# Reordering the prologue and the graph-attention tail of a fused graph-transformer kernel, with bfloat16 one-hot tables

## What was changed

Five things change together. (1) The four one-hot tables are built from bfloat16 operands and laid out with the eight edges of a partition innermost; a bfloat16 copy of the iota is made first of all on VectorE, and GpSimd makes the iota before its other constants. (2) In the prologue VectorE, ScalarE and TensorE take the same steps in another order: conversions are cut in halves (chunks 2, 3, 5, 7, 9, 10) and the mix softmax and the scores of the first head stand between the halves; TensorE takes small steps in the middle of a chunk (`between`), and four `keep_busy` products go. (3) In the tail the ELU of the last head stands between the halves of chunk 29, and the conversion of chunk 30 ahead of `o_hi(8)`. (4) The projection bias opens banks 0 and 1 before chunk 28 instead of being added after chunk 31. (5) Chunks 32 and 33 get their low parts in halves around the residual and the layer norm, and the counts of `keep_busy` products there change.

```diff
@@ -60,6 +60,7 @@
 BIG = -1e30
 SPREAD = (5, 4, 7)
 HALVED = (0, 1, 2, 3, 5, 7)
+LO_HALVED = HALVED + (FFN0, FFN0 + 1)
 BLOCK = [(j, P * i) for j, n in enumerate((4, 2, 4, 2, 4)) for i in range(n)] + [(1, 0), (1, P)]
 
 
@@ -140,7 +141,8 @@
         wkb = gz[:, 384:384 + D]
         zt1, ATs, dg = gz[:, 0:P], gz[:, P:2 * P], gz[:, 2 * P:3 * P]
         hsf = hsb[:].rearrange("p a n -> p (a n)")
-        by_t = lambda t: t.bitcast(BF16).rearrange("p (t n) -> p t n", t=8)
+        by_t = lambda t: t.bitcast(BF16).rearrange("p (n t) -> p n t", t=8)
+        iota16, e16 = by_t(gqm[:, 0:512]), stat[:, 144:160].bitcast(BF16)
         soh = [by_t(hsf[:, 0:512]), by_t(hsf[:, 512:1024])]
         doh = [by_t(hsf[:, 1024:1536]), by_t(yb[:, 0:512])]
         asb = [hsf[:, 0:FB], hsf[:, FB:2 * FB]]
@@ -299,7 +301,7 @@
 
         def onehot_of(a):
 
-            return (iota[:].unsqueeze(1).broadcast_to([P, 8, P]), edg[:, a:a + 8].unsqueeze(2).broadcast_to([P, 8, P]))
+            return (iota16, e16[:, a:a + 8].unsqueeze(1).broadcast_to([P, P, 8]))
 
         def wait(eng, s, v):
 
@@ -393,12 +395,12 @@
         @block.gpsimd
         def _(pool):
             ch = Chain(pool, pool_chain)
+            nc.gpsimd.iota(iota[:], pattern=[[1, P]], base=0, channel_multiplier=0,
+                           allow_small_or_imprecise_dtypes=True).then_inc(consts, 1)
             ch.link(nc.gpsimd.memset(ident[:], 0.0))
             nc.gpsimd.affine_select(out=ident[:], in_=ident[:], compare_op=ALU.not_equal, fill=1.0, base=0,
                                     pattern=[[-1, P]], channel_multiplier=1).then_inc(consts, 1)
             nc.gpsimd.memset(ones[:], 1.0).then_inc(consts, 1)
-            nc.gpsimd.iota(iota[:], pattern=[[1, P]], base=0, channel_multiplier=0,
-                           allow_small_or_imprecise_dtypes=True).then_inc(consts, 1)
             ch.link(nc.gpsimd.memset(mhalf, -0.5))
 
             nc.gpsimd.memset(brow[96:97, :], 0.0).then_inc(consts, 1)
@@ -519,25 +521,28 @@
             his(4)
             qkv_copy(2, 2)
             hi_halves(5)
+            qkv_copy(3, 3)
             mix_softmax(2)
-            qkv_copy(3, 3)
             his(6)
+            hi_half(7, 0)
+            qkv_copy(4, 7)
             act.wait_ge(mix_pe, 2)
             copy(mixa, ps[:, 5, 256:268], mix_act)
-            qkv_copy(4, 7)
-            hi_halves(7)
+            hi_half(7, 1)
             h_copy(0, 0, 0, used, 6)
             his(8)
             h_copy(0, 0, 1, used, 7)
+            his(9)
             hT_copy(0)
             mix_softmax(6)
-            his(9)
             act.wait_ge(mix_pe, 5)
             copy(mixa, ps[:, 5, 256:268], mix_act)
             h_copy(1, 1, 0, used, 8)
+            act.wait_ge(landed[10 % R], landed_at(10))
+            nc.scalar.activation(whi[:, 10 % S, halves2[0]], raw[:, 10 % R, halves2[0]], ACT.Copy)
             soft_exp(1)
-            his(10)
             h_copy(1, 1, 1, used, 9)
+            copy(whi[:, 10 % S, halves2[1]], raw[:, 10 % R, halves2[1]], hi_ready)
             AT_copy(1)
             hT_copy(1)
             elu_exp(1)
@@ -573,8 +578,8 @@
             AT_copy(8)
             his(29)
             elu_exp(8)
+            his(30)
             o_hi(8, 1, o6_used)
-            his(30)
             his(31)
             act.wait_ge(g_out, 1)
             copy(hsb[:, 0, 0:HALF], ps[:, 5, 0:HALF], g_copied)
@@ -778,14 +783,25 @@
                 V.tensor_tensor(xres[:].rearrange("p (a n) -> p a n", a=2), ps[:, b0:b0 + 2, 0:HALF],
                                 xres[:].rearrange("p (a n) -> p a n", a=2), ALU.add).then_inc(bias_added, 1)
 
+            dve.wait_ge(consts, 1)
+            link(V.tensor_copy(iota16, iota[:].unsqueeze(2).broadcast_to([P, P, 8])))
             dve.wait_ge(x_in, 16)
             stats_half(0)
             link(stats_half(1))
             layernorm(1)
 
+            def lo_part(c, half):
+
+                dve.wait_ge(hi_ready, c + 1)
+                a = slice(half * (SLOT // 2), (half + 1) * (SLOT // 2))
+                return V.tensor_tensor(wlo[:, c % S, a], raw[:, c % R, a], whi[:, c % S, a].bitcast(F32), ALU.subtract)
+
             def lo_half(c, half):
 
-                dve.wait_ge(hi_ready if half else first_hi, c + 1 if half else HALVED.index(c) + 1)
+                if c in HALVED and not half:
+                    dve.wait_ge(first_hi, HALVED.index(c) + 1)
+                else:
+                    dve.wait_ge(hi_ready, c + 1)
                 a = slice(half * (SLOT // 2), (half + 1) * (SLOT // 2))
                 V.tensor_tensor(wlo[:, c % S, a], raw[:, c % R, a], whi[:, c % S, a].bitcast(F32),
                                 ALU.subtract).then_inc(lo_ready if half else first_lo, 1)
@@ -799,15 +815,17 @@
             xT_lo(1)
             lo_half(0, 1)
             lo_halves(1)
+            lo_half(2, 0)
             dve.wait_ge(edges_in, 32)
             dve.wait_ge(consts, 4)
-            link(V.tensor_copy(edg, edg.bitcast(I32)))
+            link(V.tensor_copy(e16, edg.bitcast(I32)))
             for i in range(2):
                 V.tensor_tensor(soh[i], *onehot_of(8 * i), ALU.is_equal).then_inc(onehots, 1)
-            lo_halves(2)
+            lo_half(2, 1)
+            lo_half(3, 0)
             for i in range(2):
                 V.tensor_tensor(doh[i], *onehot_of(16 + 8 * i), ALU.is_equal).then_inc(onehots, 1)
-            lo_halves(3)
+            lo_half(3, 1)
 
             def head_scores():
 
@@ -837,23 +855,27 @@
             dve.wait_ge(qkv_copied, 2)
             link(V.tensor_tensor(xn[:], qkv[:, 0:D], pa[:, 0:D], ALU.mult))
             head_scores()
+            los(4)
             dve.wait_ge(count_out, 1)
             V.tensor_tensor(cnt[:], ps[:, 4, 0:P], ident[:], ALU.add).then_inc(cnt_ready, 1)
+            mix_max(1)
+            lo_half(5, 0)
             dve.wait_ge(cnt_ready, 1)
-            los(4)
-            mix_max(1)
             mix_norm(1)
-            lo_halves(5)
+            lo_half(5, 1)
             link(mix_weigh(2, qkv[:, 0:D]))
             dve.wait_ge(wk_in, 16)
             V.tensor_tensor(xn[:], xn[:], wkb, ALU.mult).then_inc(mix_dve, 1)
             los(6)
-            lo_halves(7)
+            lo_half(7, 0)
             dve.wait_ge(qkv_copied, 4)
             dve.wait_ge(mix_pe, 3)
             link(V.tensor_tensor(halves(xn[:]), ps[:, 5:7, 0:HALF], halves(qkv[:, D:2 * D]), ALU.mult))
             head_scores()
+            lo_half(7, 1)
+            mix_max(4)
             los(8)
+            mix_norm(3)
             V.tensor_scalar(cneg[:], cnt[:], 0.5, BIG, ALU.is_lt, ALU.mult)
             dve.wait_ge(small_in, 16)
             V.tensor_tensor(pick[:], ident[0:112, 0:48], ident[0:112, 64:112], ALU.add)
@@ -892,17 +914,16 @@
                 V.scalar_tensor_tensor(oTl[:], yb[:], -1.0, oTh[:].bitcast(F32), ALU.add, ALU.subtract).then_inc(oTl_ready, 1)
 
             alpha_diag(0)
-            mix_max(4)
-            mix_norm(3)
-            los(9)
+            lo_part(9, 0)
             scores(1, ps[:, 4, P:2 * P], zt1, al[:, 1:2])
             mix_weigh(4, qkv[:, D:2 * D]).then_inc(mix_dve, 1)
             weights(1, zt1)
-            los(10)
+            lo_part(9, 1).then_inc(lo_ready, 1)
             dve.wait_ge(mix_pe, 6)
             dve.wait_ge(qkv_copied, 5)
             V.tensor_tensor(halves(qkv[:, 2 * D:3 * D]), ps[:, 5:7, 0:HALF], halves(qkv[:, 2 * D:3 * D]),
                             ALU.mult).then_inc(mix_dve, 1)
+            los(10)
             elu(1)
             o_lo(1)
             alpha_diag(1)
@@ -940,8 +961,9 @@
             V.tensor_tensor(xTl[:].rearrange("p b n -> p (b n)")[:, 512:768], ps[:, 1, 0:256],
                             xTh[:].rearrange("p b n -> p (b n)")[:, 512:768].bitcast(F32), ALU.subtract).then_inc(mix_dve, 1)
             los(28)
-            los(29)
+            lo_part(29, 0)
             elu(8)
+            lo_part(29, 1).then_inc(lo_ready, 1)
             o_lo(8)
             los(30)
             los(31)
@@ -962,12 +984,13 @@
             V.tensor_scalar(dg, ident[:], al[:, 0:1], None, ALU.mult).then_inc(diag_ready, 1)
             scores(9, ps[:, 4, P:2 * P], zt1, al[:, 1:2])
             weights(9, zt1)
-            los(32)
+            lo_half(FFN0, 0)
 
             residual(0, F_out, 1)
             layernorm(2)
             xT_lo(2)
-            los(33)
+            lo_half(FFN0, 1)
+            lo_halves(FFN0 + 1)
             los(34)
 
 
@@ -1209,12 +1232,14 @@
                         ins = nc.tensor.transpose(ps[:, 2 + half, (b % 3) * P:(b % 3 + 1) * P], src[:, b * P:(b + 1) * P], ident[:])
                     ins.then_inc(xT_out, 1)
 
-            def halves_up(c, n, bank, ln=0):
+            def halves_up(c, n, bank, ln=0, between=None):
 
                 for t in range(KD):
-                    if c in HALVED and t == 0:
-                        pe.wait_ge(first_lo, HALVED.index(c) + 1)
```

(29 more changed lines are left out.)

## The computation

```python
def layer0(x, src, dst):                    # x: 128 x 768 after a layer norm
    src, dst = with_self_loops(src, dst)    # 2048 edges + 128
    h = elu(gat_conv(x, src, dst, W1, a_src1, a_dst1, b1, heads=8, out_ch=768))
    g = gat_conv(h, src, dst, W2, a_src2, a_dst2, b2, heads=1, out_ch=768)

    q, k, v = split(x @ Wqkv.T)             # 12 heads of 64
    alpha = softmax(q . w_q * SCALE)        # over the nodes
    p = (sum_n alpha * q) * k
    beta = softmax(p . w_k * SCALE)
    u = (sum_n beta * k) * v
    return g + u @ Wp.T + bp + q            # then residual, layer norm, router, experts

def gat_conv(x, src, dst, W, a_src, a_dst, b, heads, out_ch):
    h = x @ W
    e = leaky_relu(alpha_src[src] + alpha_dst[dst], 0.2)
    alpha = segment_softmax(e, dst)
    return segment_sum(h[src] * alpha, dst) + b
```

## Baseline

| | before |
| --- | --- |
| median of 3 runs | 662.32 us |
| profiled execution, its time | 664.53 us |
| profiled execution, its span | 662.6 us |
| TensorE matmul (PE) busy | 636.5 us, 96% |
| VectorE (DVE) busy | 531.9 us, 80% |
| ScalarE (ACT) busy | 422.2 us, 64% |
| mean granted TensorE clock | 0.992 |
| DMA | 196.49 MB, mean 297 GB/s |

### Profiler output for the unedited kernel

The page is one execution under the profiler, slowest core; times in us unless marked ns, Lnnn a source line. Parts: engine busy times, 40 slices in busy tenths (PEclk is TensorE's granted clock), DMA queues, the critical chain, the costliest instruction groups (busy, mean ns, idle before and its releaser), DMA issues.

```text
span 662.6 us, 9642 instructions
## 1 busy us (share of the span) xinstructions
PE 636.5 (96%) x3671; PEld 543.2 (82%) x3671; DVE 531.9 (80%) x492; ACT 422.2 (64%) x344; POOL 7.6 (1%) x17
## 2 busy tenths in 40 slices
PE   7887999999989999999999999999999999999997
PEld 5676899999977888888888888888888887995664
DVE  6986887777778988888898898888888985666764
ACT  6754777775655867677766777676777661361463
POOL 1000000000000000000000000000000000010000
PEclk9997999999999999999999999999999999999899
DMA  9998566686385799999999999999999995565000
GB/s 351 416 428 339 192 265 261 273 321 231 138 338 221 290 376 346 373 369 355 366 361 371 370 352 366 369 354 365 372 341 379 354 399 216 186 235 196 1 1 25
DMA packets 20766, 196.49 MB, mean 297 GB/s; under 512 B 2565, under 2 KB 2949, under 8 KB 6154
## 3 DMA queue, kind: packets, MB, share of 16 engines
q1 hardware_dynamic: 20746, 196.21, 76.9%
HBM read 195.80 MB, written 0.39 MB: 296 GB/s over the span
## 4 chain that ended last, share of the span: by engine, by line
PE 74%; DVE 13%; ACT 7%; issue 3%; DMA 2%; POOL 0%; SPq 0%; ACTq 0%
PE ps L1184 19%; PE ps L1186 19%; PE ps L1185 19%; ACT whi L432 4%; DVE wlo L732 4%; DVE wlo L790 3%; PE ps L1496 3%; DMA raw<-stream_d 2%; PE ps L1292 2%; PE ps L1431 2%; PE ps L1603 2%; PE ps L1611 1%; PE ps L1620 1%; PE ps L1239 1%; PE ps L1303 1%
## 5 line engine op out<-in xcount | busy, mean ns | idle before, releaser
L732 DVE TENSOR_TENSOR wlo<-raw,whi 128x3072 fp32r<-128x3072 f32 (+1 forms) x107 | 352.5, 3296 | 57.5 <-ACT whi L432 56.9
L432 ACT ACTIVATE whi<-raw 128x3072 fp32r<-128x3072 f32 (+1 forms) x107 | 291.3, 2725 | 58.4 <-PE ps L1186 58.4
L1184 PE MATMUL ps<-whi,xTh 128*128 128x512 f32 (+2 forms) x470 | 182.8, 389 | 4.0 <-DVE wlo L732 1.7
L1185 PE MATMUL ps<-wlo,xTh 128*128 128x512 f32 (+2 forms) x470 | 178.0, 379 | 0.0
L1186 PE MATMUL ps<-whi,xTl 128*128 128x512 f32 (+2 forms) x470 | 178.0, 379 | 0.0
L1184 PEld LDWEIGHTS ps<-whi,xTh 128*128 128x128 f32 x470 | 88.4, 188 | 21.5 <-DVE wlo L732 2.4
L1184 PE MATMUL ps<-whi,oTh 128*128 128x384 f32 x304 | 103.5, 340 | 2.5 <-DVE oTl L892 2.0
L1186 PEld LDWEIGHTS ps<-whi,xTl 128*128 128x128 f32 x470 | 88.2, 188 | 18.1
L1185 PE MATMUL ps<-wlo,oTh 128*128 128x384 f32 x304 | 102.1, 336 | 0.0
L1186 PE MATMUL ps<-whi,oTl 128*128 128x384 f32 x304 | 102.1, 336 | 0.0
L1185 PEld LDWEIGHTS ps<-wlo,xTh 128*128 128x128 f32 x470 | 88.3, 188 | 15.3
(11 more groups left out here) (264 smaller groups left out, 542.6 us busy)
## 6 DMA issues: line engine op xcount, KB each, us to landing
raw<-stream_d SPq DMA_DIRECT2D x111, 1536.0 KB, 8.3
raw<-stream_d SPq DMA_DIRECT2D x18, 768.0 KB, 12.1
raw<-stream_d SPq DMA_DIRECT2D x1, 1472.5 KB, 6.2
raw<-stream_d SPq DMA_DIRECT2D x1, 1280.0 KB, 7.1
qkv<-w_d SPq DMA_DIRECT2D x1, 1024.0 KB, 7.8
pa<-ga_d SPq DMA_DIRECT2D x1, 512.0 KB, 8.7
qkv<-wsm_d SPq DMA_DIRECT2D x1, 512.0 KB, 9.5
xres<-x_in_d SPq DMA_DIRECT2D x1, 384.0 KB, 2.9
```

Source lines behind the costliest of these rows:

```text
L432: nc.scalar.activation(whi[:, k % S, 0:n], raw[:, k % R, 0:n], ACT.Copy).then_inc(hi_ready, 1)
L732: V.tensor_tensor(wlo[:, k % S, 0:n], raw[:, k % R, 0:n], whi[:, k % S, 0:n].bitcast(F32), ALU.subtract).then_inc(lo_ready, 1)
L1184: mm(out, sh, wh, start=first, stop=False, skip_group_check=shared)
L1185: mm(out, sh, wl, start=False, stop=False, skip_group_check=shared)
```

## A guess before measuring

The prediction took VectorE to bound the prologue and TensorE the kernel from 90 us on. It subtracted 5.5 us for the prologue and 0.8 for the tail from 662.3, giving 656.0 us, range 651.0 to 660.5.

## Measured

The kernel needs nearly the same time, 0.49% less.

The changed kernel takes 660.05 us (median of 9 runs, 658.85 to 662.81) beside 663.42 us for the kernel before (9 runs, 662.0 to 666.79): a ratio of 0.9951, 95% interval 0.9934 to 0.9968. That is 3.4 us less; 6.3 were forecast.

The account below looks back on a forecast made before the run.

Parts of the forecast that it names:

- the sign: Whole kernel: chances 0.88 faster by over 0.2%, 0.07 within it, 0.05 slower.
- the one-hots as a saving: Prologue, VectorE: bfloat16 operands halve four one-hots of 1.2 us each, saving about 2.4 us; TensorE sees perhaps 1.5.
- which engine bounds the prologue: Prologue, 15 to 40 us: VectorE bounds it, busy 24.27 of 25 us, while TensorE idles 2.6 us.
- The order itself: Prologue: new order removes VectorE's idle 2.19 us at chunk 9 and 2.54 us at the first ELU; given 4.0 us.
- the first head's weights come 4 to 5 us earlier: Prologue: chunk 9 converted ahead and scores between halves bring the first head's attention weights about 4 to 5 us earlier.
- the prologue's 5.5 us: Whole prologue: 5.5 us gained of about 11 us that can be won there at most.
- part of 3.3 us: Prologue, 40 to 70 us: clock averages 0.89, worth up to 3.3 us; a shorter idle stretch may spare part.
- The tail: Tail, chunk 29: ELU ahead of half a conversion takes perhaps 0.8 us off TensorE's 1.55 us wait; moved bias eats some.
- Cutting the conversions of chunks 32 and 33 in halves: Tail: reorders VectorE's 6.67 us of conversions but removes none ahead of the router; given nothing.
- what the prologue gains stays gained: From 90 us on: TensorE bounds the kernel, 29.79 of 30 us busy, so the prologue's gain should stay.
- The way to a slower kernel: Prologue: ScalarE holds head's copies and exponential behind chunks 9 and 10, TensorE's low clock lasts longer; 664 us, slower chance 0.05.

## Afterwards

### Why the prediction had the sign right and the size wrong

**Main cause.** The new layout of the one-hot tables makes TensorE read them at a step of eight elements (strided reads), and that takes back 40 to 50% of what the prologue gains at the second head (2.51 of 6.25 us beside the old layout, 3.49 of 7.23 beside plain reads). With the tables read as plain runs of 128 columns and nothing else altered (the edge counts are then not the reference's), the kernel took 657.58 us, a ratio to before of 0.9907 where the changed one had 660.05 us and 0.9951; the forecast was 0.9905. The 16 count products fell from 3.58 to 1.03 us, and the attention weights of the second head came at 67.32 us instead of 70.81 (74.55 before the change).

**The step that failed: the one-hots as a saving.** The prediction counted four table instructions halved on VectorE, 2.4 us, of which TensorE would see 1.5. VectorE did save about 2.2 us (1.2 to 0.65 us each). But the layout that lets VectorE write eight edges side by side makes each product read every eighth bfloat16 column, and that was given no price. It cost 3.5 us at the second head in the profiled execution, 1.0 of them by a low clock behind the products that another execution did not have. With the tables back in the old layout, and VectorE back at 1.2 us each, head 2 came 2.51 us earlier than in the changed kernel; so the term was about -2.5 us at head 2 instead of +1.5, or -1.5 (69.81 against 68.30) in the execution without that low clock. The medians of these two kernels, 658.51 and 660.05 us, differ by 1.5 us. The one-hot part put alone into the kernel before gave 665.18 us, ratio 1.0027 (1.0004 to 1.005): no gain at all.

The Trainium skill, page "SBUF — State Buffer", section "Door 1: The DMA port swizzle", says that SBUF is read in lines of 16 bytes and that every access which crosses to a new line pays for it. The trace agrees as far as it goes: at a step of eight elements, which is 16 bytes, a product took 3.58 / 16 = 0.22 us, at a step of one 1.03 / 16 = 0.064 us. No run tries a step in between, so whether the line or any step is what costs stays open. The same section of the Trainium skill lists 8 bfloat16 elements as how far one can step for free; there the measurement differs, and eight is already on the paying side.

**The step under it: which engine bounds the prologue.** The prediction took VectorE, 97% busy from 15 to 40 us, as the bound and valued its time accordingly. In the changed kernel TensorE bounds that stretch: it is busy 24.75 of the 25 us, and VectorE stands idle for 3.77 us at one wait for it. With plain reads that wait is gone, and then VectorE's shorter tables are worth 1.2 us at the first head (52.50 us with the slow tables, 51.31 with the fast ones) and 1.0 at the second (68.30 and 67.32); the medians, 658.51 and 657.58 us, lie too close to tell. So by these traces VectorE's saving was worth not much less than the 1.5 us that it was given, and it was the unpriced reads that turned the term into a loss.

**The order itself held.** It was given 5.5 - 1.5 = 4.0 us. With tables that cost VectorE as much as before, and read plainly, the first head's weights came 3.65 us earlier and the second's 6.25 (74.55 to 68.30 us). About 2 us of what is added between the two heads is clock, by an estimate from two executions of the old order: the one at a granted clock of 0.50 from 55 to 60 us took 18.40 us from head to head, one at 1.00 there 16.32. The forecast that the first head's weights come 4 to 5 us earlier held with fast tables and plain reads (56.15 to 51.31 us), but in the changed kernel they came at 54.79, only 1.4 us earlier. So the prologue's 5.5 us were in truth 6.25 - 2.51 = 3.74 us at the second head.

**The low clock was not spared in the changed kernel, it moved.** The prediction hoped to win back part of 3.3 us. The granted clock rose from 0.89 to 0.94 between 40 and 70 us, and fell from 1.00 to 0.93 between 15 and 40, behind the strided products: what is lost is 0.06 x 30 + 0.07 x 25 = 3.55 us, no less than before. The share behind the strided products, about 1.0 us at head 2, did not come in every execution. With the tables in the old layout the granted clock was 1.00 from 15 to 70 us, so the order could spare what was hoped for, in the one execution that shows it.

**The tail.** 0.8 us were forecast, from a shorter wait of TensorE at chunk 29. That wait, 1.55 us, went altogether, and at the weights of the second GAT network the lead had grown from 3.74 to 4.49 us, by 0.75. Cutting the conversions of chunks 32 and 33 in halves was given nothing, and that was right: from these weights to the first SiLU the changed kernel takes 18.43 us, 18.21 with the halves undone and 18.22 before the change, so that from head 2 to the first SiLU 139.79 - 139.25 = 0.54 us are left. With the halves undone the kernel took 660.37 us. The halves do let TensorE run ahead and then idle 2.89 us instead of 0.78, after which the profiled execution lost 1.54 us to the low clock. The three traces with the halves (the changed kernel, the one with plain reads and the one with the old layout) have that stretch; the three without them do not. Why undoing it did not lower the median stays open; the intervals are about 0.4% wide, 2.5 us, and do not exclude a gain of 1.5 us.

**What arrives.** All that TensorE has by the experts stays through them: the lead is the same 2.74 us at 231 us and at 574 us of the profiled execution. Near 623 us a low-clock stretch took another 1.1 us of it there, in an execution 2.8 us longer than the median. The step "what the prologue gains stays gained" was right. The way to a slower kernel that the prediction named, steps of the first head held up on ScalarE, did not come about: the first ELU came 3.9 us earlier.

### What to carry to other kernels

A layout that packs one engine's output is read by another: price the consumer's access pattern, in this case 16 products of TensorE at a step of 16 bytes, before booking the producer's saving. A saving is worth what it is worth in the new order, not in the old one, so ask which engine waits after the change. And where two edits are put in together, their sum can hide that one takes back two fifths of the other.

### What the runs showed of the hardware

A 128 x 128 bfloat16 product whose two operands step by eight elements recorded 413 ns instead of 219, and its weight load 146 ns instead of 98; they followed each other at 0.22 instead of 0.064 us. Which of the two operands sets this was not tried apart.

For VectorE's comparison into 1,024 bfloat16 elements it did not suffice that all operands are bfloat16: with the edge index repeated along the innermost dimension it took 1.2 us, with eight different indices side by side 0.65 us. The Trainium skill, page "VectorE: DVE Perf Modes", section "What auto-detection actually checks", asks for 16-bit tensors with a step of one for two elements a cycle; the two layouts agree with that.

The granted clock can fall though the records show TensorE busy without a gap: behind the strided products it was 0.50 from 27.08 to 29.79 us, after a stretch from 10.8 us on without idle time. In another execution with the same products only one product behind them was slow.
